# Attention and expert layer: start-up loads merged, operand rows interleaved, scores reordered, and the natural scores' causal mask added by the vector engine

### What does this kernel compute?

```python
mod = (_silu(c) @ wmod).reshape(4, 6, 1, -1)
sa, ca, ga, sb, cb, gb = (mod[:, i] for i in range(6))
ga = (2 * (ga >= 0) - 1) * jnp.maximum(jnp.abs(ga), 0.25)   # gb likewise
h = _layernorm(x) * (1 + ca) + sa
x = x + ga * attention(h)
h = _layernorm(x) * (1 + cb) + sb
x = x + gb * experts(h)

# attention(x):
cq, ckv = _gelu(x @ wq + bq), _gelu(x @ wkv + bkv)
q = _gelu(concat([cq @ wqc + bqc, rope(x @ wqr + bqr)]))    # 16 heads of 16
k = _gelu(concat([ckv @ wkc + bkc, rope(x @ wkr + bkr)]))
v = ckv @ wv + bv
scores = where(key later than query, -inf, q @ k.T / 4)
out = softmax(scores) @ v @ wo + bo
```

### What was edited?

- stage_0 and the block that loads constants are gone. Modulation is computed within stage_a, as three rows of 512 columns on four partitions (modr), transposed to columns (modc), and its gate rows are spread over the partitions by a matmul (gate). The first half stands first in PREPARE, the second after the first batch's rope projections. Loads start at once on two queues; weights are concatenated on the host, so that 9 loads stand in place of 18.
- The 48 operand rows are laid out with the three parts interleaved, so that each load writes 16 rows that are three partitions apart.
- A step's order becomes: transposed scores of the first pair, both natural scores, transposed scores of the second pair.
- The mask matmul of the natural scores is left out; on the diagonal VectorE adds the mask and takes the maximum in one instruction for each head, in place of one reduction over two heads.

```diff
-PREPARE = []
+PREPARE = [("modr", 0), ("modc", 0)]
...
     PREPARE += [("rope", b_, k) for k in (2, 3)]
+    if b_ == 0:
+        PREPARE += [("modr", 1), ("modr", 2), ("modc", 1)] + [("gate", b) for b in range(B)]
...
             load_x(0)
+            sp.dma_start(cos_t[:], d["cos"]).then_inc(w_loaded, 16)
+            sp.dma_start(sin_t[:], d["sin"]).then_inc(w_loaded, 16)
+            sp.dma_start(wmod[:, :, 2 * E:6 * E],
+                         d["wmod"][:, 2 * E:6 * E].rearrange("(k p) n -> p k n", p=P)).then_inc(wmod_rest, 16)
             load_x(1)
...
-                        rows = slice(64 * base + HD * part, 64 * base + HD * (part + 1))
+                        rows = slice(64 * base + part, 64 * base + ROWS, PARTS)
                         for op, kind, half in ((op_k, 1, part % 2), (op_q, 0, part // 2)):
...
-                nc.vector.tensor_reduce(top[:, n % 2, kc, :, a * NT + i], ps[:, dve_bank(job):dve_bank(job) + 2, 0:width(s)],
-                                        AX.X, ALU.max).then_inc(dve_done, 1)
+                w = width(s)
+                if DIAG[s]:
+                    for h in range(2):
+                        tile = ps[:, dve_bank(job) + h, 0:w]
+                        k = a * NT + i
+                        last = nc.vector.tensor_tensor_reduce(out=tile, in0=tile, in1=causal[:, BANK - w:BANK], scale=1.0,
+                                                              scalar=NEG, op0=ALU.add, op1=ALU.max,
+                                                              accum_out=top[:, n % 2, kc, h, k:k + 1])
+                else:
+                    last = nc.vector.tensor_reduce(top[:, n % 2, kc, :, a * NT + i],
+                                                   ps[:, dve_bank(job):dve_bank(job) + 2, 0:w], AX.X, ALU.max)
+                last.then_inc(dve_done, 1)
...
             layer_norm(0)
+            modulation_row(0)
             normalise_input(0)
+            modulation_columns(0)
...
+            def modulation_row(r):
+                job = ("modr", r)
...
+                dve_slot_free(job)
+                for k in range(2):
+                    last = nc.tensor.matmul(ps[0:B, dve_bank(job), :], sT[:, k, :], wmod[:, k, r * BANK:(r + 1) * BANK],
+                                            start=(k == 0), stop=(k == 1))
+                last.then_inc(dve_full, 1)
...
+            def spread_gate(b):
+                job = ("gate", b)
...
+                nc.tensor.matmul(ps[:, dve_bank(job), :], sel[:, b, :], gate_row.rearrange("p g n -> p (g n)"),
+                                 start=True, stop=True).then_inc(dve_full, 1)
...
                     last = nc.tensor.matmul(ps[:, bank + h, 0:w], op_q[rows, slot, a, i * P:(i + 1) * P],
-                                            op_k[rows, slot, a, kc * BANK:kc * BANK + w], start=True, stop=not DIAG[s])
-                if DIAG[s]:
-                    for h in range(2):
-                        last = nc.tensor.matmul(ps[:, bank + h, w - P:w], ident_b[:], causal[:], start=False, stop=True)
+                                            op_k[rows, slot, a, kc * BANK:kc * BANK + w], start=True, stop=True)
                 last.then_inc(dve_full, 1)
...
             for t in range(NSTEP + TAIL):
-                for a in range(PAIRS):
-                    if t < NSTEP:
-                        scores_t(t, a)
-                    if t + LEAD < NSTEP:
-                        natural_scores(t + LEAD, a)
+                if t < NSTEP:
+                    scores_t(t, 0)
+                if t + LEAD < NSTEP:
+                    natural_scores(t + LEAD, 0)
+                    natural_scores(t + LEAD, 1)
+                if t < NSTEP:
+                    scores_t(t, 1)
...
-        with nc.Block() as block:
-            @block.sync
-            def _(sp):
-                sp.dma_start(ident[:], d["ident"]).then_inc(const_loaded, 16)
-                sp.dma_start(causal_sb[:], d["causal"].rearrange("a p n -> p a n")).then_inc(const_loaded, 16)
-                sp.wait_ge(const_loaded, 32)
-        stage_0(nc, d, gate_all, mod_all)
         stage_a(nc, d, ident, gate_all, mod_all)
```

More of the change, by code:

```diff
@@ L304, in stage_a @@
         h_ts = (out_t[:], probs[:, 0].rearrange("p (f c) n -> p f (c n)", f=2))
+        wmod = v[:, 2:4].rearrange("p b t h e -> p (b t h e)")[:, 0:2 * 6 * E].rearrange("p (k n) -> p k n", k=2)
+        mod_row = probs[0:B, 0].rearrange("p h n -> p (h n)")
+        sel = probs[0:B, 0, 3, :].rearrange("p (b m) -> p b m", b=B)
+        mag, sign2 = proj[0:B, 0], proj[0:B, 1]
+        gate_row = out_raw[0:B, :].rearrange("p (g n) -> p g n", g=2)
         def rope_term(kind, i):
@@ L309, in stage_a @@
         scratch = nc.dram_tensor("qk_parts", [B, 2, 2, E, S], F32, kind="Internal").ap()
-        w_loaded, w_set, ones_loaded, v_set = sem("w_loaded"), sem("w_set"), sem("ones_loaded"), sem("v_set")
+        c_loaded, wmod_loaded, wmod_rest = sem("c_loaded"), sem("wmod_loaded"), sem("wmod_rest")
+        ident_loaded, causal_loaded = sem("ident_loaded"), sem("causal_loaded")
+        w_loaded, w_late, ones_loaded = sem("w_loaded"), sem("w_late"), sem("ones_loaded")
+        ones_set, half_set, pv_set, v_set, masks_set = (sem("ones_set"), sem("half_set"), sem("pv_set"), sem("v_set"),
+                                                        sem("masks_set"))
+        silu_ready, sel_ready, gate_chain = sem("silu_ready"), sem("sel_ready"), sem("gate_chain")
         x_loaded = [sem(f"x_loaded{i}") for i in range(2)]
@@ L341, in _ @@
             load_x(0)
+            sp.dma_start(cos_t[:], d["cos"]).then_inc(w_loaded, 16)
+            sp.dma_start(sin_t[:], d["sin"]).then_inc(w_loaded, 16)
+            sp.dma_start(wmod[:, :, 2 * E:6 * E],
+                         d["wmod"][:, 2 * E:6 * E].rearrange("(k p) n -> p k n", p=P)).then_inc(wmod_rest, 16)
             load_x(1)
[L343 to L364, removed]
+            sp.dma_start(d["causal_sb"][:], d["causal"].rearrange("a p n -> p a n")).then_inc(causal_loaded, 16)
+            sp.wait_ge(ones_set, 1)
             for base in (0, 64):
@@ L463, in _ @@
             inverse_deviation(1)
+            pool.wait_ge(ident_loaded, 16)
+            pool.wait_ge(causal_loaded, 16)
+            nc.gpsimd.memset(causal[:, 0:BANK - P], 0.0).then_inc(masks_set, 1)
+            nc.gpsimd.tensor_copy(causal[:, BANK - P:BANK], d["causal_sb"][:, 0, :]).then_inc(masks_set, 1)
+            nc.gpsimd.tensor_copy(causal_t[:], d["causal_sb"][:, 1, :]).then_inc(masks_set, 1)
+            nc.gpsimd.tensor_copy(ident_b[:], ident[:]).then_inc(masks_set, 1)
+            pool.wait_ge(dve_full, DVE_NO["modr", 2] + 1)
+            nc.gpsimd.memset(v[:, 2:4, :, :, HD:HD + 1], 1.0).then_inc(v_set, 1)
             for b in range(B):
@@ L490, in add_projection @@
                                         ALU.add).then_inc(x1_ready, 1)
-            pool.wait_ge(w_loaded, 16 * N_WLOAD)
+            pool.wait_ge(w_late, 32)
+            pool.wait_ge(dve_done, DVE_NO["gate", B - 1] + 1)
             for t in range(NSTEP + TAIL):
@@ L502, in _ @@
         def _(act):
-            act.wait_ge(w_loaded, 16 * N_WLOAD)
+            act.dma_start(cT[:], d["cT"].rearrange("(k p) b -> p k b", p=P)).then_inc(c_loaded, 16)
+            act.dma_start(wmod[:, :, 0:2 * E],
+                          d["wmod"][:, 0:2 * E].rearrange("(k p) n -> p k n", p=P)).then_inc(wmod_loaded, 16)
+            act.dma_start(ident[:], d["ident"]).then_inc(ident_loaded, 16)
+            act.dma_start(w_lat[:], d["w_lat"].rearrange("(k p) n -> p k n", p=P)).then_inc(w_loaded, 16)
+            act.dma_start(w_qr[:], d["wqr"].rearrange("(k p) n -> p k n", p=P)).then_inc(w_loaded, 16)
+            act.dma_start(w_kr[:], d["wkr"].rearrange("(k p) n -> p k n", p=P)).then_inc(w_loaded, 16)
+            act.dma_start(bias[:], d["bias"]).then_inc(w_loaded, 16)
+            act.dma_start(w_c[:], d["w_c"]).then_inc(w_loaded, 16)
+            act.dma_start(w_v[:], d["w_v"]).then_inc(w_loaded, 16)
+            act.dma_start(bv_row[:], d["bv"].unsqueeze(0).broadcast_to([P, E])).then_inc(w_loaded, 16)
+            act.wait_ge(c_loaded, 16)
+            nc.scalar.activation(sT[:], cT[:], ACT.Silu).then_inc(silu_ready, 1)
+            act.dma_start(w_o[:], d["wo"].rearrange("(k p) n -> p k n", p=P)).then_inc(w_late, 16)
+            act.dma_start(bo_row[:], d["bo"].unsqueeze(0).broadcast_to([P, E])).then_inc(w_late, 16)
             def evacuate_x(b, c, f):
                 job = ("xt", b, c, f)
+                if b == 0 and c == 0 and f == 0:
+                    act.wait_ge(dve_done, DVE_NO["modc", 0] + 1)
                 act.wait_ge(act_full, ACT_NO[job] + 1)
@@ L512, in gelu_latents @@
                 job = ("lat", b, c)
+                if b == 0 and c == 0:
+                    act.wait_ge(w_loaded, 16 * N_WLOAD)
                 act.wait_ge(act_full, ACT_NO[job] + 1)
@@ L591, in _ @@
         def _(dve):
[L592 to L599, removed]
```

(101 more changed lines are left out.)

15 lines of the change are left out of this document (6 added, 9 removed).

### Where does the old version spend its time?

One profiled execution on the slowest core, in us unless ns is written; L12 is line 12 of the kernel. 1 busy time (PEld: TensorE's weight loads), 2 busy tenths in 40 slices (PEclk: granted clock), 3 DMA queues, 4 the chain that ended last, 5 costly groups with the idle time before them and its releaser, 6 DMA issues. The chain is left out here.

```text
span 1330.6 us, 18367 instructions
## 1 busy us (share of the span) xinstructions
PE 1128.5 (85%) x6832; PEld 659.9 (50%) x6832; DVE 748.0 (56%) x1166; ACT 485.5 (36%) x1013; POOL 352.5 (26%) x265
## 2 busy tenths in 40 slices
PE   4463488999999999999999998717998999999997
PEld 4232233344344344444444432305877777778786
DVE  3652357666665667667656750146456555565553
ACT  0132333566645556555555645301211112111110
POOL 0342343010000100011000100136644544545554
PEclk9686686899999999999999967857999999999999
DMA  1578733043332433453431000043113032031120
GB/s 53 162 150 148 169 135 127 2 80 49 50 65 46 71 40 40 64 97 50 50 43 45 30 1 1 16 144 119 65 48 112 0 110 109 1 111 64 33 96 17
DMA packets 55020, 93.51 MB, mean 70 GB/s; under 512 B 7940, under 2 KB 38980, under 8 KB 53924
## 3 DMA queue, kind: packets, MB, share of 16 engines
q1 hardware_dynamic: 54948, 92.54, 29.9%
HBM read 66.57 MB, written 25.30 MB: 69 GB/s over the span
## 5 line engine op out<-in xcount | busy, mean ns | idle before, releaser
L655 DVE TENSOR_REDUCE top<-ps_attn 128x2 f32<-128x1024 f32 (+3 forms) x384 | 362.4, 958 | 167.4 <-PE ps_attn L812 124.2
L563 ACT ACTIVATE probs<-ps_attn 128x512 f32<-128x512 f32 (+3 forms) x768 | 335.4, 491 | 254.3 <-PE ps_attn L840 200.8
L1366 PE MATMUL ps_ffn<-h_parts,w_in 128*128 128x512 f32 x960 | 244.2, 405 | 5.4 <-DVE hidden L1258 5.3
L1366 PEld LDWEIGHTS ps_ffn<-h_parts,w_in 128*128 128x128 f32 x960 | 180.9, 194 | 46.0 <-DVE hidden L1258 6.7
L836 PE MATMUL ps_attn<-op_q,op_k 50*128 50x512 f32 (+3 forms) x768 | 175.6, 454 | 31.4 <-ACT probs L563 28.4
L808 PE MATMUL ps_attn<-op_k,op_q 48*128 48x512 f32 (+3 forms) x768 | 167.7, 433 | 11.3 <-DVE top L655 5.4
L856 PE MATMUL ps_attn<-probs,v 128*17 128x512 f32 (+3 forms) x1536 | 168.7, 512 | 0.0
L1150 ACT ACTIVATE act_g<-ps_ffn 128x512 f32<-128x512 f32 x80 | 47.8, 598 | 322.3 <-PE ps_ffn L1366 322.3
L836 PEld LDWEIGHTS ps_attn<-op_q,op_k 50*128 50x128 f32 x768 | 74.0, 189 | 160.9 <-ACT probs L563 128.0
L1366 PE MATMUL ps_ffn<-w_out,hid_parts 128*128 128x256 f32 x960 | 140.1, 300 | 7.8 <-POOL hid_parts L1098 7.8
L489 POOL TENSOR_TENSOR x<-x,proj 128x512 f32<-128x512 f32 x16 | 20.3, 1268 | 476.0 <-DVE proj L702 476.0
(11 more groups left out here) (129 smaller groups left out, 909.9 us busy)
## 6 DMA issues: line engine op xcount, KB each, us to landing
qk_parts<-parts SPq DMA_DIRECT2D x32, 512.0 KB, 2.8
share<-combine_d SPq DMA_DIRECT2D x8, 2048.0 KB, 7.1
op_k<-qk_parts SPq DMA_DIRECT2D x96, 128.0 KB, 6.8
op_q<-qk_parts SPq DMA_DIRECT2D x96, 128.0 KB, 7.4
x<-in_x SPq DMA_DIRECT2D x6, 1024.0 KB, 9.5
x<-x SPq DMA_DIRECT2D x8, 512.0 KB, 3.3
x_b<-x SPq DMA_DIRECT2D x8, 512.0 KB, 5.5
res<-x SPq DMA_DIRECT2D x8, 512.0 KB, 4.7
```

The costliest lines, as they stand in the source:

```text
L563: nc.scalar.activation(probs[:, t % PB, h, 0:w], ps[:, act_bank(job), 0:w], ACT.Exp, scale=float(HD) ** -0.5).then_inc(act_done, 1)
L655: nc.vector.tensor_reduce(top[:, n % 2, kc, :, a * NT + i], ps[:, dve_bank(job):dve_bank(job) + 2, 0:width(s)], AX.X, ALU.max).then_inc(dv ...
L1366: last = nc.tensor.matmul(dst, stationary(a), moving(c), start=start and k == 0, stop=stop and k == 2, skip_group_check=True)
```

### How long did it take before?

| what | value |
|---|---|
| time, median of 3 runs | 1343.89 us (1336.78 to 1356.39) |
| the profiled execution: time, span | 1332.35 us, 1330.6 us |
| TensorE busy | 1128.5 us (85%) |
| VectorE busy | 748.0 us (56%) |
| ScalarE busy | 485.5 us (36%) |
| GpSimd busy | 352.5 us (26%) |
| DMA moved | 93.51 MB, mean 70 GB/s |

### What did the forecast say?

Prediction: serial start, operand loads binding the preparation, TensorE busiest in the attention loop (192 of 200 us); 24 start + 20 loads + 28 mask + 8 order = 80 us, from 1343.9 to 1264 us, range 1222 to 1302.

### Did it help?

Run time went down by 3.3%.

The changed kernel takes 1300.6 us (median of 4 runs, 1297.4 to 1304.6) against 1344.4 us of the kernel before (1336.8 to 1356.4): ratio 0.967, 95% interval 0.959 to 0.974. That is 44 us faster; 80 were forecast.

The account below looks back on a forecast made before the run.

Parts of the forecast that it names:

- the new order of the scores: Attention loop: the reordered scores hide some waits for exponentials, -8 us.
- The mask's move: Attention loop: 512 mask matmuls leave TensorE, at most 59 us; VectorE pays with extra passes; 28 us kept as gain.
- VectorE's price: Attention loop: two passes of about 0.69 us replace one reduction of 1.22 us; 2.8 us a step limits the widest steps.
- the feared doubling to 5.5 us: Loop: add-and-maximum takes 1.38 us, wide masked steps 5.5 us; adds about 130 us, ending near 1400 us; slower overall 0.04.
- The start: Serial start: modulation merged, x and weights loading from the outset; net -24 us.
- the first projections come 35 us earlier: Attention stage's start: with x and weights loading from the outset, its first projections come about 35 us earlier.
- What the second half of the modulation gives back: Start: it and the gate rows precede the next batch's transposes on TensorE; copies and products, each about 0.69 us, cost some 11 us.
- The operand loads: Preparation: rows spread over three times as many partitions should approach 200 GB/s instead of 117 and 124; about -20 us.

### Why was the prediction right in its direction and too large by 36 us?

**The largest part of the gain is the new order of the scores.** The 44 us add up so. Start and operand layout alone, with the old order and the mask on TensorE, took 1327.4 us: 17 less than the 1344.4 of the kernel before, or 25 less than the 1352.1 that it took beside this run. The new order on top took 1295.7 us, 32 less (27 if each run is taken against the kernel before beside it; the ratios to it are 0.999, interval 0.993 to 1.005, and 0.969, interval 0.957 to 0.982). The mask's move, last, brought 1300.6 us, 5 more. With the mask on VectorE the old order took 1320.2 us, so that the new one is worth 20 there. The prediction gave the order 8 us, for waits on the exponentials that it hides. The step was right in kind and mis-sized: at full clock a plain group of 12 steps falls from 36.0 to 35.4 us, with TensorE busy for 34.5 us in both, and a long one, which also finishes a batch, from 44.0 to 43.1, together some 10 us. For the rest the steadier clock is the likeliest reason. At the same mean granted clock (0.909 and 0.910) an execution in the old order took 1312.3 us and one in the new order 1299.5, 13 us apart; but the ten in the old order had clocks from 0.888 to 0.909, the longest of them, of 1333.3 us, the lowest, and the four in the new order had 0.910 to 0.918. In the kernel before the same long group took 44.0 us at a granted clock of 1.00 and 54.0 us at 0.75. That the order acts by the clock was not tried by itself.

**The mask's move, the largest term, brought nothing.** 59 us of matmuls were to leave TensorE, and 28 of them to stay as gain. With the mask put back on TensorE the kernel took 1295.7 us, with it on VectorE 1300.6. The step that failed is a silent one: that TensorE keeps its clock when work is taken from it. At full clock the size was about right: in the old order a plain group takes 36.0 us with the mask on TensorE and 34.3 with it on VectorE, 27 us in sixteen groups. VectorE's price was forecast well too: four passes of the widest pieces start 0.65 us apart, 2.6 us a step against the 2.8 of the forecast, so that the feared doubling to 5.5 us did not come. But TensorE, without the mask matmuls, is busy for only 5.83 of 7.12 us in the widest steps, with waits of 0.34 and 0.58 us in between. Its granted clock then falls from 1.00 to 0.50 (2.4 to 1.2 GHz) for some 13.6 us of the plain group that was looked at. Plain groups take 37.6 us at a mean of 0.82, where before they took 36.0; long groups, at 0.99, went from 44.0 to 40.7. That it is the clock and not VectorE is shown by giving TensorE the 512 mask matmuls back as dead work, overwritten at once, with VectorE still adding the mask: the clock returns to 1.00, plain groups take 34.4 us, and the kernel 1289.0 us, no more than the 1300.6 without the dead work. With half of the dead work the same instructions took 33.1 us at 1.00 and 37.4 us at 0.86 in one execution. The Trainium skill, "TensorE: Matmul & The Clock Gate", section "A second HAM failure mode: psum-queue depth-cycling", describes another kernel in which short idle times between groups of matmuls make the clock swing between its two levels. The trace agrees with it in the waits of 0.34 and 0.58 us ahead of the fall, and in a clock that falls again in group after group.

**The start: half of the term or less.** That the first projections come 35 us earlier was right: 20.63 us instead of 55.27. What the second half of the modulation gives back was put at 11 us and is 24.5: the second batch's transposes come only 10.1 us earlier (56.19 for 66.33). With that half left out they come at 34.09 us and the kernel takes 1278.4 us, 22 less than with it. The sum counted an operation each at 0.69 us, which the profile before shows for one VectorE operation and for no product. In fact the rows of this half, in turn with VectorE's rope products, take from 34.19 to 42.38 us, the gate rows on VectorE until 49.01, and the four gate products, one after the other with their copies, 7.16 us more. Two VectorE operations on four partitions take 2.35 and 2.55 us while GpSimd's sums run beside them, where the next ones take 0.41 and 0.68; that the sums delay them was not tried. The start alone brought the loop's first exponential 15.6 us earlier and made the kernel faster by 7 us (1335.5 for 1342.7; ratio 0.992, interval 0.987 to 0.998), where 24 were forecast.

**The operand loads: the mechanism, and half of the size.** Writing 16 rows that are three partitions apart moves 162 to 169 GB/s, where 16 consecutive rows moved 117 and 124. The 200 GB/s of loads over all partitions, taken as the rate to come near, was not reached. ScalarE's two long waits for stored parts, which stand behind these loads, shrank by 5 us each, 10 in all instead of 20. The Trainium skill, "SBUF — State Buffer", section "Door 1: The DMA port swizzle", gives a rate that grows with the number of ports reached, measured there as 104 GB/s for four ports and 189 for eight with transfers of 1 MiB. By its table a load here went from four ports to eight; the rates measured here lie somewhat above it for four and below it for eight, with transfers of 128 KB.

**The sum.** Forecast were 24 for the start, 20 for the loads, 28 for the mask and 8 for the order. Measured are 17 to 25 for start and loads together, 5 lost for the mask, and 20 to 32 for the order. So the direction came out right partly by luck: the order gave 12 to 24 us more than its term, while the largest term gave nothing. In the two profiles the first exponential came 19 us earlier instead of 44, and the loop itself was 5 us shorter instead of 36. The difference of the medians, 44 us, is larger than that of the profiles, 28 us, because the profiled execution of the kernel before lost less clock than most of its others: it took 1332 us at a mean granted clock of 0.905, and others of that kernel took from 1322 us at 0.913 to 1366 us at 0.873.

### What carries over to other kernels?

Before work is taken off a TensorE that is busy for 96% of a loop, ask what it will wait for instead and compare the granted clock group by group: here 59 us of matmuls were saved, and a plain group, with 13.6 us at about half clock in it, still became 1.6 us longer. Adding work that does nothing, in the place of what was taken away, told a fallen clock from a slower partner engine here: 37.6 us at 0.82 became 34.4 us at 1.00. When a block of set-up work is merged into a stage, price the part that now stands in the in-order queue ahead of critical work: a lead of 35 us shrank to 10.

### What did the runs show of the hardware that was not expected?

- More work, less time: 512 idle matmuls of 0.23 us each, put back into the changed kernel, shortened fifteen groups of 12 steps from 572.6 to 547.4 us between two profiled executions, with the granted clock at 1.00 instead of 0.82 in the plain ones (one of them had 0.95). By the medians, 1300.6 and 1289.0 us, less is left of it.
- Where the mask matmul stands matters. With the clock at 1.00 in both, a plain group takes 34.35 us with the (idle) mask matmuls ahead of the scores and VectorE adding the mask, and 35.39 us with them behind, adding the mask, and VectorE only reducing; TensorE is busy for 33.25 and 34.47 us with the same number of matmuls. Why was not tried.
- A maximum with an added input and an accumulator, fp32 in PSUM with a bf16 mask in SBUF, runs as a pass of 724 ns for 512 columns and a read of 143 ns, but pieces follow each other every 0.65 us: the read costs next to nothing when another pass follows.
